# Two mixture-of-experts stages of a fused MetaFormer kernel: gates spread by broadcast transfers, PSUM banks shared out anew, output products of the first expert stage one unit later

**Trace summary.** One profiled execution on the slowest core, in us unless ns is written; L12 is line 12 of the kernel. 1 busy time (PEld: TensorE's weight loads), 2 busy tenths in 40 slices (PEclk: granted clock), 3 DMA queues, 4 the chain that ended last, 5 costly groups with the idle time before them and its releaser, 6 DMA issues. The chain is left out here.

```text
span 4258.2 us, 90705 instructions
## 1 busy us (share of the span) xinstructions
PE 3969.9 (93%) x28896; PEld 1526.1 (36%) x28896; DVE 2553.1 (60%) x4721; ACT 2288.7 (54%) x4045; POOL 1706.8 (40%) x1762
## 2 busy tenths in 40 slices
PE   6999969999999999999999779999699999999999
PEld 3555533333333333333333234444333333333333
DVE  3555547777777777777777546666444444444443
ACT  3444435555555555555555423222277777777776
POOL 3454424343433334333443323333144444444443
PEclk9999989999999999999999889999799999999999
DMA  1111110000000000000000067777300000000000
GB/s 56 45 47 47 44 54 6 11 11 11 11 11 11 11 6 11 11 11 11 11 10 11 30 100 117 118 119 116 76 16 23 22 22 22 22 22 21 17 21 11
DMA packets 171183, 143.63 MB, mean 34 GB/s; under 512 B 117456, under 2 KB 118416, under 8 KB 170320
## 3 DMA queue, kind: packets, MB, share of 16 engines
q1 hardware_dynamic: 166352, 132.93, 14.9%
q10 hardware_dynamic: 4608, 8.39, 0.7%
HBM read 98.57 MB, written 42.68 MB: 33 GB/s over the span
## 5 line engine op out<-in xcount | busy, mean ns | idle before, releaser
L287 POOL TENSOR_TENSOR F_total<-F_total,F_weighted 128x512 f32<-128x512 f32 x640 | 813.0, 1270 | 1665.1 <-DVE F_weighted L505 1105.4
L630 PE MATMUL F_h_bank<-F_xs,F_w_hi 128*128 128x512 f16 x3072 | 1176.9, 383 | 36.3 <-DVE F_hidden L485 35.8
L631 PE MATMUL F_h_bank<-F_xs,F_w_lo 128*128 128x512 f16 x3072 | 1165.7, 379 | 0.0
L641 PE MATMUL F_o_bank<-F_hidden,F_w_out 128*64 128x512 f32 x4096 | 1048.2, 611 | 1.9 <-ACT F_hidden L350 0.9
L485 DVE TENSOR_TENSOR F_hidden<-F_silu,F_h_bank 128x512 f32<-128x512 f32 x1024 | 697.8, 684 | 442.0 <-ACT F_silu L354 426.2
L350 ACT ACTIVATE F_hidden<-F_h_bank,F_b 128x512 f32<-128x512 f32 x1024 | 674.5, 688 | 274.3 <-PE F_h_bank L631 264.9
L354 ACT ACTIVATE F_silu<-F_h_bank 128x512 f32<-128x512 f32 x1024 | 609.9, 597 | 285.7 <-PE F_h_bank L631 285.2
L342 ACT ACTIVATE F_gate_bc<-F_bc_bank 128x512 f32<-128x512 f32 x768 | 457.4, 596 | 468.4 <-PE F_bc_bank L619 446.8
L630 PEld LDWEIGHTS F_h_bank<-F_xs,F_w_hi 128*128 128x128 f16 x3072 | 298.3, 97 | 601.2 <-issue 182.6
L1456 DVE TENSOR_TENSOR C_products<-C_y_bank,C_t 128x512 f32<-128x512 f32 x512 | 318.1, 684 | 226.6 <-PE C_y_bank L1518 226.6
L641 PEld LDWEIGHTS F_o_bank<-F_hidden,F_w_out 128*64 128x64 f32 x4096 | 225.4, 135 | 476.3 <-issue 356.8
(11 more groups left out here) (161 smaller groups left out, 4270.1 us busy)
## 6 DMA issues: line engine op xcount, KB each, us to landing
C_windows<-padded SPq DMA_DIRECT2D x256, 152.0 KB, 5.7
A_x_cm<-in_x SPq DMA_DIRECT2D x64, 128.0 KB, 2.7
A_x_half<-in_x SPq DMA_DIRECT2D x64, 128.0 KB, 2.7
rows<-A_out SPq DMA_DIRECT2D x32, 256.0 KB, 2.0
F_x<-rows SPq DMA_DIRECT2D x32, 256.0 KB, 2.8
rows<-F_y SPq DMA_DIRECT2D x32, 256.0 KB, 2.8
C_x<-rows ACTq DMA_DIRECT2D x32, 256.0 KB, 3.9
padded<-C_part SPq DMA_DIRECT2D x256, 32.0 KB, 2.1
```

Source lines behind the costliest of these rows:

```text
L287: nc.gpsimd.tensor_tensor(total[:, c, :], total[:, c, :], weighted[:, k % 2, :], ALU.add).then_inc(added, 1)
L630: nc.tensor.matmul(dst, w_hi[m][:, w:w + 128], cols, start=True, stop=False)
L631: nc.tensor.matmul(dst, w_lo[m][:, w:w + 128], cols, start=False, stop=True).then_inc(h2_ready if m else h1_ready, 1)
L641: last = nc.tensor.matmul(o_bank[64 * e:64 * e + 64, kk % 2, :], w_out[:, column(u), :], hidden[:, u % ring, :], start=n < 2, stop=n >= up ...
```

**Starting point.**

- time, median of 3: 4258.0 us (4256.61 to 4259.25)
- profiled execution: its time, its span: 4259.98 us, 4258.2 us
- busy: PE, DVE, ACT, POOL: 93%, 60%, 54%, 40%
- first expert stage, about 640 to 2400 us: PE busy 1693.97 us of 1760, DVE 1303.32, ACT 950.53
- second expert stage, about 3080 to 4250 us: PE busy 1164.66 us of 1170, DVE 532.15, ACT 868.92
- gate-spreading matmuls (L619): 768, 387 ns each
- gate copies on ScalarE (L342): 768, 457.4 us busy
- output products (L641): 4096 records, 1048.2 us busy
- gate transposes (L611), 1440 to 1550 us (two samples): 16, 2.4 us busy, 1.9 us idle before them
- gate scaling on VectorE (L466), same stretch: 2, 1288 ns each
- GELU evictions (L350): 1024, 688 ns each

**Reference program.**

```python
def _L0_ffn_ref(x, gate_w, gate_b, w1, w2, w3):      # x: layer-normed tokens
    probs = softmax(einsum('bsd,de->bse', x, gate_w) + gate_b)
    top_probs, top_idx = jax.lax.top_k(probs, 2)
    top_probs = top_probs / jnp.sum(top_probs, axis=-1, keepdims=True)
    dispatch = jnp.sum(one_hot(top_idx, 16) * top_probs[..., None], axis=-2)
    hidden = silu(einsum('bsd,edh->bseh', x, w1)) * einsum('bsd,edh->bseh', x, w2)
    expert_out = einsum('bseh,eho->bseo', hidden, w3)
    return einsum('bseo,bse->bso', expert_out, dispatch)

def _L1_ffn_ref(x, Wr, br, ln_g, ln_b, W1, b1, W2, b2):
    weights, top_idx = normalised top 2 of softmax(x @ Wr + br)
    xe = layernorm(x)[None] * ln_g[:, None] + ln_b[:, None]
    h = gelu(einsum('end,edh->enh', xe, W1) + b1[:, None])
    y = einsum('enh,ehd->end', h, W2) + b2[:, None]
    return (weights * y at top_idx).sum(axis=1)
```

**Modification.** In both expert stages the gates, once chosen, are turned by one transpose (before: eight, in two groups), copied to SBUF by ScalarE, stored to a small DRAM array, and read back by broadcast transfers on the SP queue: for each of the two experts of a pair, one row of 1,024 values goes to 64 partitions of `gate_bc[q]`, which now holds all pairs of a sample and is double-buffered. The spreading matmuls, their bank, the ScalarE copies and the fp16 high/low split of the gates are gone. `misc` becomes `x_bank` and `y_bank` (one and the same bank in the first expert stage). In the first expert stage the first branch keeps 2 banks, the second gets 4 (waits apart for each), `silu` gets 4 slots, the output bank goes from 2 to 1, and output products and their weighing come one unit later (`lag = 2`). There the norm reads a transfer of its own (`x_ln`) and the preparation of the next sample starts earlier; the search of the top two is cut in four pieces.

```diff
-    ups, pps = 2 * units, 2 * pairs
+    ups = 2 * units
+    adds = pairs - 1
+    lag = 1 if gelu else 2
...
-        at_sum, at_centre, at_square, at_variance, at_norm = 10, 10, 12, 14, 14
-        at_turn, at_high, at_router, at_top, at_tanh, at_gates = 18, (19, 21), 22, 23, 25, 26
-        at_half, at_residual = 24, 25
+        at_sum, at_centre, at_square, at_variance, at_norm = 0, 1, 3, 5, 6
+        at_turn, at_high, at_router, at_top, at_tanh, at_gates = 10, (11, 13), 15, (16, 17, 18, 19), 21, 22
+        at_half, at_residual, at_last, at_last_residual, at_columns = 24, 25, 7, 8, 27
...
+        gate_t = [sb(f"gate_t{q}", [8 * experts, 128]) for q in range(2)]
+        gate_bc = [sb(f"gate_bc{q}", [128, pairs, 1024]) for q in range(2)]
...
-        h_bank, o_bank = psum("h_bank", [128, 4, 512]), psum("o_bank", [128, 2, 512])
-        bc_bank, misc = psum("bc_bank", [128, 512]), psum("misc", [128, 512])
+        if gelu:
+            h_bank, o_bank = psum("h_bank", [128, 4, 512]), psum("o_bank", [128, 2, 512])
+            x_bank, y_bank = psum("x_bank", [128, 512]), psum("y_bank", [128, 512])
+        else:
+            h_bank, h2_bank = psum("h_bank", [128, 2, 512]), psum("h2_bank", [128, 4, 512])
+            o_bank, x_bank = psum("o_bank", [128, 1, 512]), psum("x_bank", [128, 512])
+            y_bank = x_bank
...
+            def store_gates(n, q):
+                sp.wait_ge(gate_ready, n + 1)
+                sp.dma_start(gate_rows[q].rearrange("e (g t) -> (e g) t", g=8), gate_t[q][:, :]).then_inc(gates_out[q], 16)
+
+            def spread_gates(n, q, half):
+
+                sp.wait_ge(gates_out[q], half * 16 + 16)
+                at_least(sp, weighted_ready, n * 2 * pairs - 2 * pairs)
+                for k in range(pairs):
+                    for e in range(2):
+                        src = gate_rows[q][2 * k + e:2 * k + e + 1, :].to_broadcast([64, 1024])
+                        sp.dma_start(gate_bc[q][64 * e:64 * e + 64, k, :], src).then_inc(gates_in[k], 16)
...
+            def gate_columns(n, q, half):
+                act.wait_ge(gates_turned, n + 1)
+                at_least(act, gates_out[q], half * 16)
+                nc.scalar.activation(gate_t[q][:, :], y_bank[0:8 * experts, 0:128], ACT.Copy).then_inc(gate_ready, 1)
...
-            def spread_gates(i, kk):
-                act.wait_ge(bc_mm, i * pps + kk + 1)
-                at_least(act, weighted_ready, i * pps + kk - 3)
-                nc.scalar.activation(gate_bc[:, kk % 4, :], bc_bank[:, :], ACT.Copy).then_inc(bc_ready, 1)
...
-                    at_least(act, hidden_ready, i * ups + u - 1)
-                    nc.scalar.activation(silu[:, u % 2, :], h_bank[:, u % 2, :], ACT.Silu).then_inc(silu_ready, 1)
+                    at_least(act, hidden_ready, i * ups + u - 3)
+                    nc.scalar.activation(silu[:, u % 4, :], h_bank[:, u % 2, :], ACT.Silu).then_inc(silu_ready, 1)
...
-                nc.vector.tensor_tensor(hidden[:, u % ring, :], silu[:, u % 2, :], h_bank[:, 2 + u % 2, :], ALU.mult
+                nc.vector.tensor_tensor(hidden[:, u % ring, :], silu[:, u % 4, :], h2_bank[:, u % 4, :], ALU.mult
...
+            def weigh(i, q, g):
+
+                c, k = g // pairs % 2, g % pairs
+                chunk = i * 2 + g // pairs
+                dve.wait_ge(o_ready, i * 2 * pairs + g + 1)
+                if c == 0:
+                    dve.wait_ge(gates_in[k], (i + 1) * 32)
...
+                    ins = nc.vector.tensor_tensor(dst, o_bank[:, 0, :], gate_bc[q][:, k, c * 512:c * 512 + 512], ALU.mult)
...
-                    k = u - (upp + 2)
-                    if k % upp == 0 and not (first if k < 0 else tail):
-                        weigh(i, k // upp)
+                    k = u - (upp + lag + 1)
+                    if k % upp == 0 and k < 0 and not first:
+                        weigh(i - 1, 1 - q, 2 * pairs + k // upp)
+                    if k % upp == 0 and k >= 0 and not tail:
+                        weigh(i, q, k // upp)
...
+            def turn_gates(n, i):
                 pe.wait_ge(gates_ready, n + 1)
...
+                at_least(pe, y_bank_read, i * 2 + 1)
+                nc.tensor.transpose(y_bank[:, 0:128], gates[:, :, :].rearrange("p e g -> p (e g)"), identity[:, :]
+                                    ).then_inc(gates_turned, 1)
-
-            def spread_gates(i, q, kk):
-                c, k = kk // pairs, kk % pairs
-                pe.wait_ge(gate_ready, i * 2 + c + 1)
-                at_least(pe, bc_ready, i * pps + kk)
-                nc.tensor.matmul(bc_bank[:, :], pair_rows[:, k, :], gate_t[q][:, c * 512:c * 512 + 512],
-                                 start=True, stop=True).then_inc(bc_mm, 1)
...
-                at_least(pe, hidden_ready, i * ups + u - (3 if gelu else 1))
                 for m in range(n_in):
-                    dst = h_bank[:, u % 4 if gelu else 2 * m + u % 2, :]
+                    if gelu:
+                        at_least(pe, hidden_ready, i * ups + u - 3)
+                        dst = h_bank[:, u % 4, :]
+                    elif m == 0:
+                        at_least(pe, silu_ready, i * ups + u - 1)
+                        dst = h_bank[:, u % 2, :]
+                    else:
+                        at_least(pe, hidden_ready, i * ups + u - 3)
+                        dst = h2_bank[:, u % 4, :]
...
-                pe.wait_ge(hidden_ready, i * ups + (kk + 1) * upp)
-                at_least(pe, weighted_ready, i * pps + kk - 1)
+                pe.wait_ge(hidden_ready, i * ups + (g + 1) * upp)
+                at_least(pe, weighted_ready, i * 2 * pairs + g - gelu)
...
-                    k = u - (upp + 1)
+                    k = u - (upp + lag)
                     if k % upp == 0 and not (first if k < 0 else tail):
                         outputs(i, k // upp)
```

More of the change, by code:

```diff
@@ L125, in moe_stage @@
             x_next = sb("x_next", [128, 512])
+        else:
+            x_ln = [sb(f"x_ln{q}", [128, 512]) for q in range(2)]
         x = [sb(f"x{q}", [128, 512]) for q in range(2)]
         xs = [sb(f"xs{q}", [128, 1024], F16) for q in range(2)]
-        gate_t = [sb(f"gate_t{q}", [64, 1024], F16) for q in range(2)]
+        gate_t = [sb(f"gate_t{q}", [8 * experts, 128]) for q in range(2)]
+        gate_bc = [sb(f"gate_bc{q}", [128, pairs, 1024]) for q in range(2)]
         y = [sb(f"y{q}", [128, 512]) for q in range(2)]
@@ L151, in moe_stage @@
         x_in = [sem(f"x_in{q}") for q in range(2)]
+        x_ln_in = None if gelu else [sem(f"x_ln_in{q}") for q in range(2)]
         y_out = [sem(f"y_out{q}") for q in range(2)]
@@ L158, in moe_stage @@
         margin_ready, tanh_ready, gates_ready = sem("margin_ready"), sem("tanh_ready"), sem("gates_ready")
-        gates_turned, gate_hi_t, gate_ready = sem("gates_turned"), sem("gate_hi_t"), sem("gate_ready")
+        gates_turned, gate_ready = sem("gates_turned"), sem("gate_ready")
+        gates_out = [sem(f"gates_out{q}") for q in range(2)]
+        gates_in = [sem(f"gates_in{k}") for k in range(pairs)]
         h1_ready, h2_ready = sem("h1_ready"), sem("h2_ready")
         silu_ready, hidden_ready = sem("silu_ready"), sem("hidden_ready")
-        bc_mm, bc_ready = sem("bc_mm"), sem("bc_ready")
         o_ready, weighted_ready, added = sem("o_ready"), sem("weighted_ready"), sem("added")
@@ L207, in sample @@
                     load_x(i + 2, q)
+                if not gelu and left > 1:
+                    load_x_ln(i + 2, q)
                 if not gelu and left:
@@ L211, in sample @@
                     store(i - 1, 1 - q)
-            load_x(0, 0)
+                if left:
+                    store_gates(i + 1, 1 - q)
+                    spread_gates(i + 1, 1 - q, half + q)
+            if gelu:
+                load_x(0, 0)
+            else:
+                load_x_ln(0, 0)
             for dst, src in loads:
@@ L217, in _ @@
                 load_x(1, 1)
+            else:
+                load_x_ln(1, 1)
+                load_x(0, 0)
+            store_gates(0, 0)
+            spread_gates(0, 0, 0)
             over_samples(sp, samples, sample)
@@ L278, in norm, with add_pair @@
                                         ).then_inc(normed_ready, 1)
-            def add_pair(i, kk):
-                c, k = kk // pairs % 2, kk % pairs
-                chunk = i * 2 + kk // pairs
+            def add_pair(i, g):
+                c, k = g // pairs % 2, g % pairs
+                chunk = i * 2 + g // pairs
                 if k:
-                    pool.wait_ge(weighted_ready, i * pps + kk + 1)
-                    at_least(pool, added, chunk * (pairs - 1) + k - 1)
+                    pool.wait_ge(weighted_ready, i * 2 * pairs + g + 1)
+                    at_least(pool, added, chunk * adds + k - 1)
                     nc.gpsimd.tensor_tensor(total[:, c, :], total[:, c, :], weighted[:, k % 2, :], ALU.add
@@ L363, in sample @@
                         y_to_channels(i - 1, 1 - q, half - 1 + q, 1)
```

(143 more changed lines are left out.)

112 lines of the change are left out of this document (40 added, 72 removed).

**Effect.** New time over old: 1.0507, so slower.

The changed kernel takes 4473.05 us (median, 4469.05 to 4477.65) against 4257.31 for the kernel before: 5.07% slower, ratio 1.0507 with a 95% interval of 1.0489 to 1.0525. The forecast was slower, at 4335 us in a range of 4250 to 4420: the right side, but the time lies outside the range, and the measured loss (216 us) is almost three times the forecast one (77 us).

What follows compares the result with a forecast made beforehand. TensorE bounds both expert stages before; afterwards the one-bank chain paces the first. 4258 + 165 (first stage) - 90 (second) + 10 (stage starts) = 4343 us, stated as 4335 for possibly more hidden work; range 4250 to 4420.

Steps and rivals of the forecast that it cites:

- The main cause: First expert stage: with one output bank, the wait for weighing makes a pair 3.61 us, 7.2 us a sample more.
- the strongest opposite case: Both expert stages: added banks let VectorE run early, TensorE stays the bound, about 3930 us; faster by over 0.2%: 0.12.
- the prediction's own terms: Expert stages: spreading matmuls, 0.31 us each, 16 a sample in first, 8 in second; gate transposes, about 1 us a sample.
- The step that failed most: Gate transfers, 4 MB a sample in 60 us: no wait expected, but some 5 us at each stage's start.
- Credits: First expert stage: gate transposes gone (1 us a sample) and work fitting into TensorE's wait (about 1 us).
- The wait of output products for GELU: Second expert stage: closer-following units make output products wait about 0.1 us a group, cutting the 3.5 us a sample gain to 2.8.

**Why the prediction was right in its direction and wrong in its size.**

**The main cause, forecast and shown.** In the first expert stage the changed kernel has one output bank, and VectorE weighs an output product only behind the hidden product of the unit that TensorE starts after it. So the next output product waits for a chain: output product, first branch of the next unit, SiLU, hidden product, weighing. The prediction added this up to 3.61 us a pair from the trace of before (0.03 of it to wake TensorE, for which it had no row; in the changed kernel this took 0.06, from 1504.96 to 1505.02); the measured pair is 3.63 us, where before it was 3.16 and TensorE's own work would need 2.85. With a second output bank, taken from the second branch's four and nothing else changed, the pair took 2.84 us and the kernel 4079.6 us; with the single bank kept and the weighing put ahead of the hidden product, 2.84 us and 4076.7 us. Either is about 395 us below the changed kernel's 4473, and 4% below the kernel before. So one ordering on VectorE turned a change worth 4% into a loss of 5%.

**What the strongest opposite case said.** It held that the added banks would let VectorE run ahead, keep TensorE the bound, and give about 3930 us. The added banks of the second branch did not shorten the chain. Its price was too low as well: the prediction's own terms, 6 us a sample in the first expert stage and 90 us in the second, give 3977 us and not 3930, and even with the chain open the kernel takes 4077 to 4080. Part of the rest is the loop's turn: with two output banks one pair at each of the 12 turns took 7.5 us on average instead of 2.84, 56 us in all.

**The step that failed most: no cost was seen in the gate transfers.** The prediction gave them 5 us at each stage's start and nothing else. It asked only whether the gates land in time, and they do: one wait of 1.7 us for them in the whole kernel. What they delay is something else. They leave at the end of a sample, 4 MB at once, and fill the DMA engines for some 18 us (4.2 MB at the 228 GB/s that the profile shows); in every second sample the loop over samples turns just then, and VectorE starts no instruction for 7.2 to 7.9 us there instead of 2.6 to 3.0. With the transfers cut to an eighth of their size the gap was 2.5 to 2.8 us again and the stage 79 us shorter. This is more than half of the 138 us between forecast and result. The Trainium skill, page "Runtime: NRT & Kernel Launch", section "Instruction fetch mechanics", says that each sequencer fetches its code over a DMA queue of its own, and that a taken branch to a target outside the fetched window waits for a DMA fetch of it. The trace agrees: packets of the instruction queue, 8 KB each, follow VectorE's branch in the kernel before (at 1415.61 and 1416.68 us behind the branch at 1414.63), and with the gate transfers in flight one is recorded only at 1406.57, 5.6 us behind the branch at 1400.99. With the small transfers it is at 1382.54, 1.4 us behind a branch at 1381.17.

**The clock was taken as full throughout.** The prediction foresaw 20% idle time for TensorE in the first expert stage (23% came) and yet priced its matmuls at full clock. The granted clock there fell from 1.00 to 0.96: 34 stretches at half rate, 164 us in all, for instance 0.50 from 1409.5 to 1416.3 us, after 6.75 us of idle time at the turn of the loop, where an output product took 1.98 us instead of 1.08. Twelve of them follow the 12 turns and cost about 17 us, which is in the 79 us above; the other 22 follow a wait of about 2.6 us once a sample (next paragraph) and cost some 9 us. The Trainium skill, page "TensorE: Matmul & The Clock Gate", section "Part 1: The HAM clock gate (the "warmup" mystery)", has the gate passing either half or all of the clock's pulses, by how busy the array was; the trace agrees, with nothing but 0.50 and 1.00 in single stretches.

**Credits counted too high in the first expert stage.** The prediction took 1 us a sample for the gate transposes and 1 us for work hidden in TensorE's wait off the 7.2 us a sample of the chain: 5.2 us net, 165 us in all. Without the cost of the transfers the stage was still 215 us longer than before (2002.7 against 1787.9), 6.7 us a sample. Sixteen pairs of 3.63 us instead of 3.16 are 7.5 us a sample, so only some 0.8 of the 2 us of credits came. The gate computation on VectorE, two operations of 1.3 us among others, stands in the chain that now sets the pace, as in the pair from 1505.02 to 1510.51 us of the changed kernel:

```profile
1505.19 1.35 DVE L479 TENSOR_TENSOR F_gate<-F_gate,F_top 128x128 f32<-128x128 f32 x1
...
1510.51 1.08 PE L683 MATMUL F_o_bank<-F_hidden,F_w_out 128*64 128x512 f32 x4 [2.58 <-DVE F_weighted L543]
```

Two pairs of nearly every sample take 5.5 and 4.3 to 5.2 us instead of 3.63. The clock is the small part of this: the second of them takes 4.33 us at full clock and 4.72 on average where it meets the half clock, which with the small transfers comes to 0.24 us a sample. The loop's turn costs somewhat more as well, even with the small transfers: its two pairs take 8.6 us against 7.4 where no turn falls in them (before the change 7.0 against 6.3).

**Second stage: 90 us less forecast, 70 measured.** The wait of output products for GELU was forecast at 0.1 us a group, about 26 us in all; in the trace they wait 26.2 us, 19.1 of it put down to GELU. What was missed is a new wait of the gate transpose for ScalarE to empty the bank it shares with the output's transposes: 29.7 us, 31 times, where the gate transposes waited 3.4 us before. After (two lines) and before (one line), busy, mean ns | idle before:

```profile
L683 PE MATMUL F_o_bank<-F_hidden,F_w_out 128*64 128x512 f32 x2040 | 494.0, 604 | 26.2 <-ACT F_hidden L384 19.1
L654 PE MATMUL F_y_bank<-F_identity,F_gates 128*128 128x128 f32 x31 | 9.3, 301 | 29.7 <-ACT F_y_t L374 29.7
```
```profile
L611 PE MATMUL F_misc<-F_identity,F_gates 128*32 128x128 f32 x248 | 37.1, 272 | 3.4
```

Taken off the forecast these 26 us would leave 64; why it is 70 was not traced.

**The sum.** 165 and 90 forecast, with 10 for the stages' start, gave 4343, of which 8 were then taken off without a working. Measured: 294 more (79 through the transfers, 215 the rest), 70 less, and nothing at the starts (6 us less).

**What to carry to other kernels.**

When a buffer goes from two to one, write down the chain from filling it to filling it again in the consumer's program order, with the durations of the trace, and compare it with the producer's own work in between; if the consumer does another wait first, put the emptying ahead of it before adding buffers. Replacing TensorE work by bulk transfers is not free for engines that wait for none of them: look where loops branch, and keep bursts away from there or make them smaller. Where a bound engine becomes idle, price its clock too.

**What the runs showed of the hardware that was not expected.**

- A burst of 4 MB of broadcast transfers in flight raised the gap behind VectorE's branch from under 3 us to over 7, though no instruction waited for their data. The kernels with two banks and with the weighing first still have it (5.8 to 7.6 and 5.3 to 6.6 us in all 12 turns), hidden only in part; with 0.5 MB a sample it is 2.5 to 2.8 us. That the gap follows the size of the transfers is shown; that the fetch packets themselves queue behind the data packets is the likely reading, but was not seen packet by packet.
- The second expert stage's turns show none of this. The largest gap among the first instructions behind the branch went from 0.8 to 3.0 us with bursts of 2 MB, but from 4 us before to 12 us behind the branch no packet of an instruction queue is recorded, at any of the 12 turns before the change and at 11 of them after it. So nothing there points to fetch; what VectorE waits for was not looked into.
- New idle time of TensorE can lower the clock of a kernel that had it full: the first expert stage's mean granted clock was 1.00 before, 0.96 after, 0.98 with the chain open. The last two kernels lack the same spreading matmuls, so their removal alone is not the cause. With the chain open the only half-rate stretches of that stage, 12 in each kernel, follow the 12 turns; with it closed there are 22 more.
